# Layer 0 of a graph network: messages scattered as three bfloat16 parts instead of float32

**Profile.** How to read it: one execution, slowest core, us unless ns; L and a number is a source line. 1 busy time by engine, 2 the same in 40 slices (tenths; PEclk the granted TensorE clock), 3 DMA queues, 4 the chain that set the end, 5 groups by cost and what they waited for, 6 DMA issues and landing times.

```text
span 3671.0 us, 60974 instructions
## 1 busy us (share of the span) xinstructions
PE 2335.8 (64%) x19647; PEld 1878.5 (51%) x19647; DVE 1865.0 (51%) x2944; ACT 743.0 (20%) x1745; POOL 2278.8 (62%) x2185
## 2 busy tenths in 40 slices
PE   3355666566566666766656666754567777777775
PEld 2244555455445545555545555543545555555554
DVE  5354534344444444444444444533467777677664
ACT  1311211111111111211111111211242222222221
POOL 5635666666666666666666666665335666666664
PEclk9765655555655565555566655565667878777776
DMA  7745766666557665766567656653546767676761
GB/s 220 193 149 166 187 197 182 179 171 197 170 167 196 189 178 163 198 178 191 167 170 192 195 164 182 180 158 99 144 123 152 180 150 186 147 183 151 175 158 44
DMA packets 695286, 621.65 MB, mean 169 GB/s; under 512 B 495876, under 2 KB 605432, under 8 KB 690736
## 3 DMA queue, kind: packets, MB, share of 16 engines
q1 hardware_dynamic: 604152, 403.49, 42.5%
q0 software_dynamic: 69440, 107.94, 10.8%
q10 hardware_dynamic: 21624, 109.32, 8.6%
HBM read 351.93 MB, written 268.62 MB: 169 GB/s over the span
## 4 chain that ended last, share of the span: by engine, by line
another core or an unknown queue 27%; PE 23%; issue 20%; DVE 17%; ACT 2%; DVEq 2%; ACTq 1%; SPq 0%; DMA 0%; POOL 0%; POOLq 0%
PE ps_p L1272 6%; PE ps_p L1205 4%; PE ps_g L1255 4%; PE ps_w L1272 4%; DVE arena L1676 4%; DVE arena L1688 3%; PE ps_g L1256 3%; DVE arena L1691 2%; DVE ranking L1603 1%; DVE src_rest L1661 1%; DVE rank L1607 1%; ACT plain_e L921 1%; DVE equal L1576 1%; DVE arena L1707 1%
## 5 line engine op out<-in xcount | busy, mean ns | idle before, releaser
L798 POOL DMA_INDIRECT gathered_rows<-node_table_l,plain_slot x1116 | 1184.4, 1061 | 682.0 <-issue 316.0
L768 POOL DMA_INDIRECT edge_store<-side,slot_idx x1054 | 1086.7, 1031 | 627.1 <-issue 387.0
L1205 PE MATMUL ps_p<-w_both,side 80*128 80x128 f32 x3228 | 774.4, 405 | 353.3 <-issue 169.9
L1205 PEld LDWEIGHTS ps_p<-w_both,side 80*128 80x128 f32 x3228 | 667.7, 298 | 431.1 <-issue 252.5
L1676 DVE TENSOR_TENSOR arena<-par,dst_rel 128x1024 f32<-128x1024 f32 (+1 forms) x476 | 526.2, 1106 | 669.4 <-remote 578.6
L979 ACT ACTIVATE arena<-arena 128x512 f32<-128x512 f32 (+1 forms) x616 | 366.4, 595 | 2380.6 <-remote 1158.7
L1272 PE MATMUL ps_w<-arena 128*64 128x128 f32 (+1 forms) x5708 | 633.6, 355 | 221.8 <-issue 173.5
L1272 PEld LDWEIGHTS ps_w<-arena 128*64 128x64 f32 x5708 | 443.5, 196 | 350.6 <-issue 296.1
L1688 DVE TENSOR_TENSOR arena<-ps_g,arena 128x512 f32<-128x512 f32 (+1 forms) x476 | 299.3, 629 | 515.8 <-remote 409.8
L1272 PE MATMUL ps_p<-arena 128*64 128x128 f32 x3332 | 331.2, 327 | 146.6 <-issue 69.2
L1255 PE MATMUL ps_g<-tab,src_rest 125*128 125x128 bf16 x1292 | 230.3, 274 | 233.4 <-DVE src_rest L1661 117.1
(11 more groups left out here) (139 smaller groups left out, 2021.7 us busy)
## 6 DMA issues: line engine op xcount, KB each, us to landing
edge_store<-zeros SPq DMA_DIRECT2D x34, 3300.0 KB
arena<-edge_store SPq DMA_DIRECT2D x34, 1650.0 KB
side<-attr SPq DMA_DIRECT2D x172, 256.0 KB
arena<-edge_store SPq DMA_DIRECT2D x34, 1056.0 KB
src_rest<-mark_rows ACTq DMA_DIRECT2D x34, 832.0 KB
src_store<-src_rest SPq DMA_DIRECT2D x34, 832.0 KB
arena<-edge_store SPq DMA_DIRECT2D x34, 594.0 KB
plain_store<-plain_e SPq DMA_DIRECT2D x35, 512.0 KB
```

The costliest lines, as they stand in the source:

```text
L768: pool.indirect_dma_start(out=store, in_=stage[:, c, i, :], in_offset=None, out_offset=bass.IndirectOffsetOnAxis(ap=slot_idx[:, s, t + i:t ...
L798: pool.indirect_dma_start(out=rows[s][:, i, :], out_offset=None, in_=table[layer], in_offset=bass.IndirectOffsetOnAxis(ap=plain_slot[:, s, ...
L1205: last = pe.matmul(ps_p[bank][:, i * P:(i + 1) * P], attr_buf[:, slot, e:e + P], w_both[:, :], start=True, stop=True)
```

**Old kernel.**

| What | Value |
|---|---|
| Measured, median of 3 | 3674.23 us (3669.6 to 3675.72) |
| Profiled execution | 3672.94 us, span 3671.0 us |
| PE / weight load busy | 2335.8 us (64%) / 1878.5 us (51%) |
| VectorE (DVE) busy | 1865.0 us (51%) |
| ScalarE (ACT) / GpSimd (POOL) busy | 743.0 us (20%) / 2278.8 us (62%) |
| Two turns of layer 0 (rank L1607 at 1412.79 us to 1561.11 us) | 148.3 us |
| Granted TensorE clock, 300 to 2100 us / 2620 to 3600 us | 0.57 to 0.58 / 0.76 of full speed |
| PE idle ended by "issue", 1412 to 1561 us (two turns), lines 1205, 1272, 1255, 1256 | 12.4 + 9.2 + 4.3 + 2.0 us |

**Computes.**

```python
src, dst: 206250 edges over 6250 nodes, sorted by dst; D = 64
h = relu(layernorm(x))
msg = relu(h[src] + (edge_attr_16 @ W_edge.T + b_edge))          # layer 0
agg = segment_sum(msg, dst, num_segments=6250)
g = (h + agg) @ W1.T + b1
x = x + relu(batchnorm(g)) @ W2.T + b2
h = relu(layernorm(x))
Y = relu(concat(h[src], edge_attr_64) @ M_W.T + M_b)               # layer 1
x = x + relu(concat(h, segment_sum(Y, dst)) @ U_W.T + U_b)
```

**Patch.** Only layer 0 changes. ScalarE writes the ReLU as bfloat16 (the high part); VectorE subtracts it from the float32 message (`rest_of`); ScalarE rounds the remainder to bfloat16 (the middle part); VectorE subtracts again and rounds (`low_of`), in the step of the next unit, behind that unit's adds. High and middle form 128 columns of weights and fill both halves of PSUM; the low part is a second matmul onto the middle's half. The one-hot of the destinations becomes bfloat16. The buffers lie in the memory that the float32 ones had. Some semaphores of the set-up are merged.

```diff
             def relu(layer, step, slot, nt):
                 d = dense_sems[layer]
                 act.wait_ge(d.scattered, step + 1)
-                act.activation(msg[:, slot, 0:nt, :], pre[:, slot, 0:nt, :], ACT.Relu).then_inc(d.relu_done, 1)
+                if SPLIT[layer]:
+                    act.activation(upper_parts[:, slot, 0:nt, 0, :], pre[:, slot, 0:nt, :], ACT.Relu).then_inc(d.relu_done, 1)
+                    act.wait_ge(d.rest_set, step + 1)
+                    act.activation(upper_parts[:, slot, 0:nt, 1, :], pre[:, slot, 0:nt, :], ACT.Copy).then_inc(d.middle_set, 1)
+                else:
+                    act.activation(msg[:, slot, 0:nt, :], pre[:, slot, 0:nt, :], ACT.Relu).then_inc(d.relu_done, 1)
...
-                pe.wait_ge(d.relu_done, step + 3)
+                pe.wait_ge(d.low_set if SPLIT[layer] else d.relu_done, step + 3)
...
                 for t in range(nt):
+                    if SPLIT[layer]:
+                        match = match_b[:, slot, t, 0:width]
+                        if t > 0:
+                            pe.matmul(sums[D:2 * D, 0:width], low_part[:, slot, t, :], match, start=False, stop=False)
+                        mm = pe.matmul(sums[:, 0:width], upper_parts[:, slot, t, :, :].rearrange("p k d -> p (k d)"), match,
+                                       start=(first and t == 0), stop=(last and t == nt - 1))
+                        if t == 0:
+                            pe.matmul(sums[D:2 * D, 0:width], low_part[:, slot, t, :], match, start=False, stop=False)
+                        continue
                     mm = pe.matmul(sums[t % 2 * D:(t % 2 + 1) * D, 0:width], msg[:, slot, t, :], dst_match[:, slot, t, 0:width],
                                    start=(first and t <= 1), stop=(last and t >= nt - 2))
...
+            def rest_of(layer, step, slot, nt):
+
+                d = dense_sems[layer]
+                dve.wait_ge(d.relu_done, step + 3)
+                dve.scalar_tensor_tensor(out=pre[:, slot, 0:nt, :], in0=pre[:, slot, 0:nt, :], scalar=0.0,
+                                         in1=upper_parts[:, slot, 0:nt, 0, :], op0=ALU.max, op1=ALU.subtract).then_inc(d.rest_set, 1)
+
+            def low_of(layer, step, slot, nt):
+
+                d = dense_sems[layer]
+                dve.wait_ge(d.middle_set, step + 1)
+                dve.tensor_tensor(low_part[:, slot, 0:nt, :], pre[:, slot, 0:nt, :], upper_parts[:, slot, 0:nt, 1, :],
+                                  ALU.subtract).then_inc(d.low_set, 1)
...
+                if SPLIT[layer] and before:
+                    low_of(layer, step - 1, 1 - slot, before)
                 match_dst(layer, step, slot, nt, dst_rel[:, p, j:j + nt], WINDOW)
+                if SPLIT[layer]:
+                    rest_of(layer, step, slot, nt)
```

More of the change, by code:

```diff
@@ L84 @@
 JOINT = (True, True)
+SPLIT = (True, False)
 COLUMNS_AT = 4
@@ L138, in __init__ @@
         self.gathered = own("gathered")
-        self.high_added = own("high_added")
+        if JOINT[layer]:
+            self.high_added = own("high_added")
         self.rows_used = own("rows_used")
@@ L143, in __init__ @@
         self.relu_done = own("relu_done")
+        if SPLIT[layer]:
+            self.rest_set = own("rest_set")
+            self.middle_set = own("middle_set")
+            self.low_set = own("low_set")
         self.dst_matched = own("dst_matched")
@@ L355, in build @@
         dst_match = cols(arena, at, 2 * UNIT * WINDOW).rearrange("p (s t w) -> p s t w", s=2, w=WINDOW)
+        match_b = cols(arena, at, UNIT * WINDOW).bitcast(BF16).rearrange("p (s t w) -> p s t w", s=2, w=WINDOW)
+        upper_parts = cols(arena, at + UNIT * WINDOW, 2 * UNIT * D).bitcast(BF16).rearrange("p (s t k d) -> p s t k d", s=2, k=2, d=D)
         at += 2 * UNIT * WINDOW
@@ L359, in build @@
         msg = cols(arena, at, 2 * UNIT * D).rearrange("p (s t d) -> p s t d", s=2, d=D)
+        low_part = cols(arena, at, UNIT * D).bitcast(BF16).rearrange("p (s t d) -> p s t d", s=2, d=D)
         at += 2 * UNIT * D
@@ L401, in build @@
         consts_set = sem("consts_set")
-        iota_turned = sem("iota_turned")
+        setup_mm = sem("setup_mm")
         counted_set = sem("counted_set")
@@ L405, in build @@
         marks_set = sem("marks_set")
-        base_rows_set = sem("base_rows_set")
-        base_ints_set = sem("base_ints_set")
-        bases_spread = sem("bases_spread")
         windows_ready = sem("windows_ready")
@@ L411, in build @@
         late_v = sem("late_v")
-        late_t = sem("late_t")
         filled = [sem(f"filled{s}") for s in range(2)]
@@ L467, in build @@
         sums_done = per_layer("sums_done")
-        bn_stat = sem("bn_stat")
         bn_v = sem("bn_v")
@@ L1106, in _ @@
                 evacuate(2, 0, c)
-            act.wait_ge(bases_set, 1)
+            act.wait_ge(bases_set, 4)
             begin(0)
@@ L1121, in _ @@
             if_general(act, more, lambda: general(0))
-            act.wait_ge(bn_v, 1)
+            act.wait_ge(bn_v, len(STAT_CHUNKS) + 1)
             act.activation(bn_t[:, 0:1], bn_mv[:, 1:2], ACT.Sqrt, bias=prm("eps", D)).then_inc(bn_std, 1)
-            act.wait_ge(bn_v, 5)
+            act.wait_ge(bn_v, len(STAT_CHUNKS) + 5)
             act.wait_ge(src_stored[0], NB * 16)
@@ L1383, in _ @@
             pe.wait_ge(par_landed, 16)
-            pe.matmul(ps_w[:, 0:1], prm("iota", 1), prm("ones", 1)[:, 0:1], start=True, stop=True).then_inc(iota_turned, 1)
+            pe.matmul(ps_w[:, 0:1], prm("iota", 1), prm("ones", 1)[:, 0:1], start=True, stop=True).then_inc(setup_mm, 1)
             pe.wait_ge(consts_set, 5)
@@ L1391, in _ @@
             prefix(2, 0)
-            pe.wait_ge(base_rows_set, 2)
-            pe.matmul(ps_w[:, 0:NB + PARTS], prm("ones", 1), base_row[:, :], start=True, stop=True).then_inc(bases_spread, 1)
+            pe.wait_ge(bases_set, 2)
+            pe.matmul(ps_w[:, 0:NB + PARTS], prm("ones", 1), base_row[:, :], start=True, stop=True).then_inc(setup_mm, 1)
             for g in range(NG):
@@ L1402, in _ @@
                 project_first(2, 0, c)
-            pe.wait_ge(bases_set, 1)
+            pe.wait_ge(bases_set, 4)
             pe.wait_ge(split_done[0], NG)
@@ L1417, in _ @@
                 last = pe.transpose(ps_p[0][0:1, i * P:(i + 1) * P], value, prm("identity"))
-            last.then_inc(late_t, 1)
+            last.then_inc(setup_mm, 1)
             pe.wait_ge(late_v, 13)
@@ L1473, in _ @@
                 dve.sem_inc(d.plain_used, 2 * NV)
+            for layer in range(2):
+                if SPLIT[layer]:
+                    dve.sem_inc(dense_sems[layer].low_set, 2)
             dve.sem_inc(e_general.accumulated, 1)
@@ L1544, in window_starts @@
                 dve.tensor_copy(base_row[:, 0:NB], marks[0:1, :, 1].rearrange("a (g t) -> a g t", t=BUCKET)[:, :, 0])\
-                    .then_inc(base_rows_set, 1)
+                    .then_inc(bases_set, 1)
                 dve.tensor_copy(base_row[:, NB:NB + PARTS], plain_dst[0:1, :].rearrange("a (g t) -> a g t", t=PLAIN)[:, :, 0])\
-                    .then_inc(base_rows_set, 1)
-                dve.wait_ge(base_rows_set, 2)
-                dve.tensor_copy(base_int[:, :], base_row[:, :]).then_inc(base_ints_set, 1)
+                    .then_inc(bases_set, 1)
+                dve.wait_ge(bases_set, 2)
+                dve.tensor_copy(base_int[:, :], base_row[:, :]).then_inc(bases_set, 1)
             def window_ends():
-                dve.wait_ge(bases_spread, 1)
+                dve.wait_ge(setup_mm, 2)
                 dve.tensor_scalar(minus_base[:, :], ps_w[:, 0:NB + PARTS], -1.0, None, ALU.mult).then_inc(bases_set, 1)
@@ L1637, in general_needed @@
                     dve.tensor_reduce(extremes[:, i:i + 1], ext[:, i, :], AX_X, op).then_inc(late_v, 1)
-                dve.wait_ge(late_t, 1)
+                dve.wait_ge(setup_mm, 3)
                 for i, op in enumerate((ALU.max, ALU.min, ALU.max)):
@@ L1675, in match_dst, with bucket_step @@
                 dve.wait_ge(d.scattered, step + 1)
-                dve.tensor_tensor(dst_match[:, slot, 0:nt, 0:width], iota[:, 0:width].unsqueeze(1).broadcast_to([P, nt, width]),
+                dve.tensor_tensor((match_b if SPLIT[layer] else dst_match)[:, slot, 0:nt, 0:width], iota[:, 0:width].unsqueeze(1).broadcast_to([P, nt, width]),
                                   rel.unsqueeze(2).broadcast_to([P, nt, width]), ALU.is_equal).then_inc(d.dst_matched, 1)
-            def bucket_step(layer, g, p, u, step, slot):
+            def rest_of(layer, step, slot, nt):
[8 more added lines that the diff above has]
+                                  ALU.subtract).then_inc(d.low_set, 1)
+            def bucket_step(layer, g, p, u, step, slot, before):
                 d, (j, nt), at = dense_sems[layer], UNITS[u], 2 * layer
@@ L1683, in bucket_step @@
                 dve.wait_ge(d.gathered, units(g, u))
-                dve.wait_ge(d.relu_done, step + 1)
```

(33 more changed lines are left out.)

**Estimate beforehand.** No engine was taken as busy throughout layer 0; VectorE paced each turn's head. Costs of 2.5 to 4 us less gains of 1.2 to 1.5 gave 33 to 83 us over 33 turns; taking 40 gave 3714 us, range 3645 to 3775.

**Effect.** Run time went up by 6.7%.

The kernel after takes 3919.08 us, median of 10 runs (3906.59 to 3943.82); the kernel before, run beside it, 3673.61 us (3665.8 to 3693.29). The ratio is 1.0672, with a 95% interval of 1.0646 to 1.0697: 245 us slower, outside the range of 3645 to 3775 us.

The account below looks back on a forecast made before the run.

Parts of the forecast that it names:

- the side: Whole kernel: predicted slower, chance 0.65, against 0.25 for faster and 0.1 for within 0.2%.
- the scatter's term: TensorE's scatter in layer 0: 8 tiles in about 1.7 us against 1.98, gaining 1.2 to 1.5 us a turn.
- the gather's pitch: TensorE's free part: a gather pair of 128 and 64 moving columns advances by 0.15 to 0.16 us.
- a starved stretch: TensorE late in each turn: matmuls paid by count, two records a tile as before, so no gain.
- The passes' price at the head: Head of each turn: two units' added VectorE passes put 2.5 us ahead of the source match.
- The price of the longer chain: ReLU to scatter, through rest, middle, next adds and low: shows at one or two more units, within 2.5 to 4 us a turn.
- the other passes fall into VectorE's idle time: VectorE away from the head: most of its added 10 us a turn was expected to be absorbed.
- The low end of the sum: Net over 33 turns: 33 to 83 us slower, of which 40 us was taken.
- the 83 to 132 us: Layer 0, head passes and longer chain: 2.5 to 4 us a turn over 33 turns, before the scatter's gain.
- Layer 1 stays: Layer 1: no change in time was expected.
- The case for a faster kernel: Head waits made up later, shorter scatter counting 1.2 us in all 33 turns: 3635 us; chance of faster 0.25.

**Why the prediction was right on the side and far off in the size.**

The main cause of the loss is VectorE's two extra passes a unit: with them alone, in front of the old float32 scatter, the kernel took 3833.16 us against 3670.38, 4.4 of the 6.7 points (per cent of the time before). The second cause is the new scatter, 2.6 points by itself (3769.1 us), because it changes between weights of 128 and 64 columns at every tile. The side came out right through the passes; the scatter's term had the wrong sign.

- **The scatter was taken to be a little cheaper** (1.7 us for 8 tiles, by counting columns at the gather's pitch, so 1.2 to 1.5 us a turn gained). This is the step that failed, and with it the sign of a term: 8 tiles take 3.48 us against 1.91 before, and the new scatter alone costs 99 us, 3.0 us for each of 33 turns. The pitch was read off a gather, whose pairs all have weights of 128 columns. In the scatter each change of width puts a weight load on the path, 0.22 to 0.25 us from matmul to matmul against 0.11 us between two of a width. With the matmuls ordered by width 8 tiles take 2.10 us, and the whole change 1.0469 of the time before in place of 1.0672. Even ordered so, nothing was gained over the float32 scatter at this granted clock (0.50).
- The Trainium skill, "TensorE: Matmul & The Clock Gate", Part 3 (The mechanism), has weight loads pulled ahead of matmuls in flight when they go to a row group that does not conflict or into a background weight buffer. The trace agrees between weights of one width (loads 0.03 us apart) and not where the width changes (loads that start only with their own matmul, 0.30 and 0.17 us idle before them).
- **That a starved stretch gains or loses nothing by a cheaper or dearer matmul** held roughly. The new scatter alone gave TensorE some 12 us more of busy time a turn, and a steady turn grew by 2 us. But behind the last ranking layer 0 has an end that soon stores no edges, and there TensorE was busy 57 us longer and the time grew by 41 us with the new scatter alone, by 53 us with the whole change. The prediction had one price for all turns.
- **The passes' price at the head** (2.5 us a turn for four passes ahead of the source match) was right in size: taking those four away gave 3.21 to 1.27 points, 72 us, 2.2 us a turn. The wait behind it was another. The prediction had the next gather wait for the source match; the rows show GpSimd's first edge store waiting for VectorE's slot indices, made just ahead of that match, 1.11 us from one to the other, and its pause went from 6.1 to 3.6 us. The price of the longer chain (up to 1.5 us a turn) was right as well: 1.2 points or 1.4 us a turn, with an uncertainty of half a point.
- **That the other passes fall into VectorE's idle time** was wrong. With no pass at the head and nobody waiting for any, 1.27 points (47 us, 1.4 us a turn) were still lost. In that kernel GpSimd's pauses are as before (24.9 us a turn against 25.1) while its issues take 51.3 us against 49.0, so the loss agrees with GpSimd being slower beside a busier VectorE. No run made the passes without slowing GpSimd, and ScalarE's second copy stood in that kernel too, so this part was argued and not shown.
- **The low end of the sum was taken, 40 us, since a starved TensorE would fetch ahead.** No run shows TensorE fetching ahead, and nothing was won back: the passes alone cost 163 us, more than the 83 to 132 us that were put down for them, and the scatter came on top. Starved matmuls look like slack, yet GpSimd's transfers take over 60% of a turn and pause until VectorE's slot indices are made and an early unit's scatter is done. That pause grew from 2.8 to 4.0 us to 5.7 to 8.6 us, ended by the scatter in the whole change and by the slot indices with the passes alone. That a pause of this stream is lost to the turn is read from these rows.
- **Layer 1 stays** was right: from the batch norm to the end 1015.6 us before, 1019.5 after.

The case for a faster kernel rested on the shorter scatter, which did not exist.

**What to carry to other kernels.**

Matmuls whose weights differ in width should be issued in runs of one width, and a pitch should not be carried over from matmuls that all have the same width. An engine that is idle half of the time is not free: price a new pass by where it stands in that engine's order, and look for the stream that fills most of the turn and for which of its waits ends last: it can be another after the change. Stretches at the end of a loop, where that stream thins out, can have another limit and need a price of their own.

**What the runs showed of the hardware.**

VectorE can start late behind TensorE's records. In the kernel after, the last matmul of a unit's gather (PE's timeline):

```profile
1525.88 0.26 PE L1265 MATMUL ps_g<-tab,src_rest 125*128 125x64 bf16 x1
```

VectorE's add that reads it:

```profile
1537.51 0.69 DVE L1723 TENSOR_TENSOR arena<-ps_g,arena 128x512 f32<-128x512 f32 x1 [12.76 <-remote]
```

and GpSimd's stream at that time:

```profile
1534.32 0.96 POOL L772 DMA_INDIRECT edge_store<-side,slot_idx  x1 [0.30 <-issue]
1538.54 0.96 POOL L772 DMA_INDIRECT edge_store<-side,slot_idx  x1 [3.26 <-remote]
```

The add starts 11.4 us after the gather's last record ends, and 2.2 us after GpSimd's stream has paused. VectorE's longest wait of this kind is 12.8 us in each steady turn after, and in most turns 5.3 us before. Whether TensorE's signal is late or the record early, and whether GpSimd's stream is the cause, stays open; no run tried it.
